# Delta-rule stage on eight cores: half-steps of a triangular inverse placed inside other matmul units, and key units in swapped banks

### What is the reference?

```
def delta(x, gates_w, gates_b, lr_w, lr_b, out_w, out_b):
    N, T, C = x.shape
    q, k, v = split(x @ gates_w + gates_b, 3, axis=-1)
    lr = x @ lr_w + lr_b
    k = k / norm(k, axis=-1, keepdims=True)
    K = tril(einsum('ntc,nsc->nts', k, k), k=-1)
    A = K + eye(T)
    u = solve_triangular(A, v, lower=True)
    score = einsum('nsk,ntk->nst', q, k)
    y = einsum('nst,ntv->nsv', score, lr * u)
    return y @ out_w + out_b
```

### What does the change do?

Each unit of G is issued in two parts, three quarters of its matmuls and then the last quarter, and the half-step of the next block's inverse stands between the two parts. On VectorE the half-step's operation stands ahead of the unit's addition to G instead of behind it. The eight key units of a block take the other bank: unit 0 goes to PX (before: PW), unit 1 to PW, and so on; unit 0 no longer waits for the last nb_MT, units 1 to 7 do.

```diff
--- before.py
+++ after.py
@@ -756,11 +756,12 @@
                 n = 8 * m + dk
                 pe.wait_ge(AT_IN[m % 2], 16 * (m // 2 + 1))
                 pe.wait_ge(S.wg_in0, 16)
-                pe.wait_ge(S.c_nMT, 6 * m)
                 pe.wait_ge(S.c_nM, 2 * m)
+                if dk >= 1:
+                    pe.wait_ge(S.c_nMT, 6 * m)
                 pe.wait_ge(S.c_kev, n - 1)
                 for ck in range(NCT):
-                    i = pe.e.matmul(WX[dk % 2][:, :], wg_s[:, C * ck + 128 * dk:C * ck + 128 * (dk + 1)],
+                    i = pe.e.matmul(WX[1 - dk % 2][:, :], wg_s[:, C * ck + 128 * dk:C * ck + 128 * (dk + 1)],
                                     AT[m % 2][:, 512 * ck:512 * (ck + 1)], start=(ck == 0), stop=(ck == NCT - 1))
                 i.then_inc(S.c_kmm, 1)
 
@@ -896,7 +897,8 @@
                                         ut[:, C * jj + 512 * h:C * jj + 512 * (h + 1)], start=(jj == 0), stop=(jj == 3))
                 i.then_inc(S.c_smm, 1)
 
-            def g_unit(m, ik):
+            def g_unit(m, ik, jjs):
+
                 if ik < 2:
                     pe.wait_ge(S.c_u, 4 * (m + 1))
                     pe.wait_ge(S.kh_in, 16 * (m + 1))
@@ -905,12 +907,13 @@
                         pe.wait_ge(S.c_sa, 8 * m + 7 + ik)
                 else:
                     pe.wait_ge(S.c_ga, 8 * m + ik - 1)
-                for jj in range(4):
+                for jj in jjs:
                     for h in range(2):
                         i = pe.e.matmul(AB[ik % 2][:, 512 * h:512 * (h + 1)],
                                         khat[:, 512 * ik + 128 * jj:512 * ik + 128 * (jj + 1)],
                                         wt[:, C * jj + 512 * h:C * jj + 512 * (h + 1)], start=(jj == 0), stop=(jj == 3))
-                i.then_inc(S.c_gmm, 1)
+                if jjs[-1] == 3:
+                    i.then_inc(S.c_gmm, 1)
 
 
             pe.wait_ge(S.a_krelu, 8 * NM)
@@ -971,9 +974,11 @@
                     for n in range(8):
                         v2_unit(pe, n)
                 for ik in range(NCT):
-                    g_unit(m, ik)
+                    g_unit(m, ik, range(3))
                     if nx:
                         step(m + 1, ik)
+                    g_unit(m, ik, range(3, 4))
+                    if nx:
                         if ik == 5:
                             off(m + 1, 0)
                         if ik == 7:
@@ -1105,10 +1110,10 @@
                 if nx:
                     a_ev(m + 1)
                 for ik in range(NCT):
-                    g_add(m, ik)
                     if nx:
                         step(m + 1, ik)
-                    else:
+                    g_add(m, ik)
+                    if not nx:
                         v2_ev(v, 8 + ik)
 
         def act_c(a, first):
@@ -1116,7 +1121,7 @@
                 n = 8 * m + dk
                 a.wait_ge(S.c_kmm, n + 1)
                 a.wait_ge(S.kh_in, 16 * (m - 1))
-                a.e.activation(out=KT[m % 2][:, 512 * dk:512 * (dk + 1)], in_=WX[dk % 2][:, :], func=AF.Identity,
+                a.e.activation(out=KT[m % 2][:, 512 * dk:512 * (dk + 1)], in_=WX[1 - dk % 2][:, :], func=AF.Identity,
                                bias=kb_c[:, dk:dk + 1]).then_inc(S.c_kev, 1)
 
             def lr_ev(m):
```

### What did one profiled run look like?

One profiled execution on the slowest core, in us unless ns is written; L12 is line 12 of the kernel. 1 busy time (PEld: TensorE's weight loads), 2 busy tenths in 40 slices (PEclk: granted clock), 3 DMA queues, 4 the chain that ended last, 5 costly groups with the idle time before them and its releaser, 6 DMA issues.

```text
span 3749.5 us, 46770 instructions; the slowest of 8 cores (3725.4 to 3749.5 us)
## 1 busy us (share of the span) xinstructions
PE 3348.1 (89%) x16594; PEld 1504.4 (40%) x16594; DVE 2099.6 (56%) x2915; ACT 1343.3 (36%) x1769; POOL 254.6 (7%) x140
## 2 busy tenths in 40 slices
PE   4697898898999999999998969899999999999997
PEld 1243343344444444444444423333333333333333
DVE  4777777663445445445444255555555565655554
ACT  3355455444333333333332123333333333333332
POOL 2307226000000000000000000000000000000000
PEclk9899999889999999999999979999999999999999
DMA  9567677636111211211216632322332222333321
GB/s 213 153 181 214 180 206 222 152 110 171 34 46 35 57 46 35 57 46 34 57 34 112 129 68 74 75 67 73 79 72 70 75 72 69 77 79 79 79 68 51
DMA packets 480740, 351.55 MB, mean 94 GB/s; under 512 B 405376, under 2 KB 405376, under 8 KB 480512
## 3 DMA queue, kind: packets, MB, share of 16 engines
q1 hardware_dynamic: 462928, 306.57, 32.4%
q0 software_dynamic: 16288, 41.95, 5.3%
q10 hardware_dynamic: 1296, 0.04, 0.0%
HBM read 181.78 MB, written 88.08 MB: 72 GB/s over the span
## 4 chain that ended last, share of the span: by engine, by line
PE 62%; DVE 18%; issue 11%; ACT 6%; DMA 2%; DVEq 0%; SPq 0%; ACTq 0%
PE PA L300 5%; PE PA L1407 5%; PE PB L309 5%; PE PX L1414 5%; PE PW L1414 4%; PE PB L1407 3%; PE PB L1488 3%; PE PA L1488 3%; PE PA L910 3%; PE PW L763 3%; PE PA L851 3%; PE PX L763 3%; PE PB L851 3%; DVE bnA L1546 3%; DVE xrT L381 2%
## 5 line engine op out<-in xcount | busy, mean ns | idle before, releaser
L300 PE MATMUL PA<-wr_s,xrT 128*128 128x512 bf16 x1024 | 257.1, 409 | 59.7 <-ACT r_sb L582 59.7
L309 PE MATMUL PB<-wv_s,kactT 128*128 128x512 bf16 x1024 | 246.3, 396 | 41.6 <-DVE x1b L420 32.2
L1407 PE MATMUL PA<-wr_s,xrT 128*128 128x512 bf16 x1024 | 241.5, 391 | 42.8 <-ACT r_sb L1741 38.3
L1618 DVE SCALAR_TENSOR_TENSOR r_sb<-PB,r_sb 128x1024 f32<-128x1024 f32 x64 | 78.3, 1223 | 350.5 <-PE PB L1407 293.1
L1407 PE MATMUL PB<-wv_s,kact 128*128 128x512 bf16 x1024 | 231.4, 379 | 0.0
L420 DVE SCALAR_TENSOR_TENSOR x1b<-PB,r_sb 128x1024 f32<-128x1024 f32 x64 | 78.3, 1224 | 213.4 <-PE PB L309 147.5
L300 PEld LDWEIGHTS PA<-wr_s,xrT 128*128 128x128 bf16 x1024 | 105.5, 104 | 202.6 <-issue 118.4
L309 PEld LDWEIGHTS PB<-wv_s,kactT 128*128 128x128 bf16 x1024 | 103.5, 101 | 174.4 <-issue 80.6
L1407 PEld LDWEIGHTS PA<-wr_s,xrT 128*128 128x128 bf16 x1024 | 101.6, 100 | 175.0 <-issue 64.1
L1157 ACT ACTIVATE S_b<-S_f 128x1024 bf16<-128x1024 f32 x120 | 126.8, 1057 | 120.4 <-DVE S_f L1049 111.5
L1407 PE MATMUL PA<-m_s,bt 128*128 128x512 bf16 x512 | 118.6, 386 | 47.2 <-DVE a1b L1534 45.6
(11 more groups left out here) (239 smaller groups left out, 6234.7 us busy)
## 6 DMA issues: line engine op xcount, KB each, us to landing
x0a<-X SPq DMA_DIRECT2D x64, 512.0 KB, 5.7
X1S<-x1b SPq DMA_DIRECT2D x64, 512.0 KB, 3.2
x1i<-X1S SPq DMA_DIRECT2D x64, 512.0 KB, 3.8
OUT<-x1i SPq DMA_DIRECT2D x64, 512.0 KB, 2.9
x0b<-X SPq DMA_DIRECT2D x15, 2048.0 KB, 12.7
A0N<-a0nb SPq DMA_DIRECT2D x64, 256.0 KB, 4.7
xtok<-A0N SPq DMA_DIRECT2D x16, 1024.0 KB, 5.8
pstg<-WG POOLq DMA_DIRECT2D x24, 512.0 KB, 5.5
```

The lines of the kernel that those rows point to most:

```text
L300: i = pe.e.matmul(PA[:, 512 * h:512 * (h + 1)], xr[:, 512 * ck + 128 * j:512 * ck + 128 * (j + 1)], wr_s[:, C * ck + 512 * h:C * ck + 512 ...
L309: i = pe.e.matmul(PB[:, 512 * h:512 * (h + 1)], kactT[:, 512 * dk + 128 * j:512 * dk + 128 * (j + 1)], wv_s[:, C * dk + 512 * h:C * dk + 5 ...
L1407: i = pe.e.matmul(bank[:, 512 * h:512 * (h + 1)], lhs[:, 512 * ck + 128 * j:512 * ck + 128 * (j + 1)], rhs[:, C * ck + 512 * h:C * ck + 51 ...
```

### What were the times without the change?

| what | value |
|---|---|
| time, median of 3 runs | 3746.74 us (3740.8 to 3752.54) |
| profiled execution: its time | 3751.14 us |
| profiled execution: span of the slowest core | 3749.5 us |
| spans of the eight cores | 3725.4 to 3749.5 us |
| TensorE busy, whole span | 3348.1 us (89%) |
| VectorE / ScalarE busy, whole span | 2099.6 us (56%) / 1343.3 us (36%) |
| chain that ended last | TensorE 62%, VectorE 18%, issue 11%, ScalarE 6%, DMA 2% |
| delta stage, 1100 to 1200 us: TensorE busy, granted clock | 97.82 us, 1.00 |
| same stretch: VectorE / ScalarE busy | 49.64 us / 35.72 us |

### Faster or slower?

About level: a run takes 0.32% less time than it did.

The kernel with the change takes 3732.86 us (median of 16 runs) against 3742.91 us before (16 runs); the ratio is 0.9968, with a 95% interval of 0.9953 to 0.9982, so 7 to 18 us faster. The profiled execution took 3733.51 us. Executions in which one die ran at a lower clock are left out of all ratios here, and the delta stage is read on cores whose granted clock there was 1.00.

What follows compares the result with a forecast made beforehand. TensorE was taken to set the pace at full clock, with only short waits to win. 14 x 1.0 + 15 x 0.5, about 22 us of 3746.74, gave 3725 us, range 3712 to 3741.

Steps and rivals of the forecast that it cites:

- about 1.0 us a block: First key unit: its wait for the last nb_MT costs 0.84 + 0.16 us a block, all won back in PX.
- net 0.5 us a block: G units with the half-steps moved inside: 1.36 us of waits won, less two growing waits, about 0.5 us a block.
- Each nb_Q wait costs 0.34: Odd half-steps in the G units: each wait for nb_Q costs 0.34 us, a block 1.36, all won back.
- Some 0.4 us new idle: Half-step 0 stands 0.43 us earlier, while nb_A ends just in time for its old place: some 0.4 us idle.
- About 0.45 more: Reads of S after the last sum of G: less work covers that sum, so about 0.45 us more wait.
- already 0.33 idle: Reads of S before the change: TensorE already idle 0.33 us until the last unit's sum of G releases them.
- The forecast's way to a slower kernel: Sums behind half-steps release PA, PB late; six units a block wait about 0.5 us, 45 us; about 3770 us; slower 0.04.
- Forecast in all were 22 us: Whole kernel: 14 x 1.0 us from key units plus 15 x 0.5 from G, about 22 us of 3746.74.
- faster by over 0.3%: Total time: the outcome given chance 0.76, against 0.20 for within 0.3% and 0.04 for slower.

### Why was the prediction right on the sign and too large in size?

The main cause of the gain is the bank of the first key unit. Before, that unit wrote PW, which ScalarE was still emptying into nb_MT, and it began 1.23 us behind the half-step ahead of it, where 0.22 is the distance without a wait. In PX it begins 0.22 us behind, in every block. The wait in the kernel before, on its core 7:

```profile
1156.56 0.39 PE L827 MATMUL PW<-nb_MT,nb_Q 128*128 128x128 bf16 x4
1157.05 0.60 ACT L1142 ACTIVATE nb_MT<-PW 128x512 bf16<-128x512 f32 x1 [3.04 <-PE PW L827]
1157.79 1.89 PE L763 MATMUL PW<-a0nT,wg_s 128*128 128x512 bf16 x8 [0.84 <-ACT nb_MT L1142]
```

With the swap of banks alone, 14 blocks took 986.1 us against 1000.1: 14.0 of the 15.9 us that the whole change takes out of the delta stage, and the ratio of that kernel was 0.9946 (0.9911 to 0.9982). The forecast of "about 1.0 us a block", 14 blocks, was exact. The Trainium skill, "PSUM — Partial Sum Buffer", section "PSUM bank collisions raise a hardware error", says that PSUM is to be guarded by semaphores by bank and quadrant, in the simple version by bank, and not by address. This case's trace agrees as far as it goes: with TensorE writing one bank from 1149.68 us and ScalarE reading the other from 1149.94 to 1150.54, neither held the other up.

Moving the half-steps into the G units was forecast to net 0.5 us a block. It nets 0.17: the stretch from the first G unit to the first read of S fell from 19.99 to 19.82 us, and with the half-steps moved alone 14 blocks took 998.1 us, 2.0 us less than before, at a ratio of 0.9994 (0.9980 to 1.0007). Point by point:

- "Each nb_Q wait costs 0.34", four a block, 1.36: right. The distances before an odd half-step were 2.08 us in the median where a unit takes 1.73; four of them are 1.40 us, and all four went. But the fourth stood where its going gave no time back (third point).
- "Some 0.4 us new idle" at half-step 0: right. It stands 0.43 us earlier in the program and starts at the same 1.73 us behind the first G unit, since nb_A comes out behind VectorE's sum of S. With nb_A made ahead of that sum it started at 1.29 us and 14 blocks lost another 6.0 us.
- "About 0.45 more" at the reads of S: this term was mis-sized, it came out at 0.80 us. The reads start 0.26 us behind the end of the last sum of G, before and after, so that sum sets their start: from the end of the last unit of G to the reads it is 1.81 us in both kernels. What TensorE has to do in those 1.81 us has shrunk, and not only by half-step 7, which now stands ahead of the unit's last quarter, with its 0.45 us. The fourth wait for nb_Q, 0.35 us ahead of that half-step, lay in the same stretch. The forecast counted it as won and left it out of what had run under the sum.

The usual block of the kernel before, in the timeline of its core 7, looks like this:

```profile
1218.67 1.22 DVE L1058 TENSOR_TENSOR G_f<-G_f,PB 128x1024 f32<-128x1024 f32 x1
1218.68 0.38 PE L823 MATMUL PX<-nb_Q,nb_MT 128*128 128x128 bf16 x4 [0.19 <-DVE nb_Q L1022]
1218.90 0.39 PE L827 MATMUL PW<-nb_MT,nb_Q 128*128 128x128 bf16 x4
1219.13 1.04 PE L837 MATMUL PU<-kT 128*128 128x256 bf16 x8
...
1220.14 1.89 PE L851 MATMUL PA<-S_b,kT 128*128 128x512 bf16 x8
```

The sum runs under half-step 7 and the off-diagonal unit (L837), and the reads start 1.02 us behind that unit's start in the median. That is 0.15 beyond the 0.87 us that it takes when nothing holds them, as measured with the first read released by its own bank's sum. After the change they start 1.82 us behind it, 0.95 beyond. So a block nets 1.40 - 0.43 - 0.80 = 0.17 us; or, with only the three waits that gave time back, 1.05 - 0.43 - 0.45, the same 0.17.

The forecast's "already 0.33 idle" was read from an unusual block. The view of waits of the kernel before counts such a wait once in its 15 blocks:

```profile
PE PA L851 <- DVE G_f L1058: 0.3, 1, 0.3
```

In that third block VectorE's last sum began 0.35 us late. This is not what made the term too small, since the same block lost the same 0.80 us: its reads started 1.37 us behind the off-diagonal unit before (1147.40 to 1148.77) and start 2.17 us behind it after, on core 1:

```profile
1118.71 1.04 PE L838 MATMUL PU<-kT 128*128 128x256 bf16 x8
1120.88 1.46 PE L852 MATMUL PA<-S_b,kT 128*128 128x512 bf16 x6 [1.13 <-DVE G_f L1063]
```

The forecast's way to a slower kernel, sums that hold PA and PB in the middle of the stretch, did not happen. After half-step 0, the units run at 3.90 us a pair, which is 2 x 1.73 + 2 x 0.22, with no idle at all.

Forecast in all were 22 us. With the sizes measured, the terms give 14 x 1.00 + 14 x 0.17, about 16.4 us, for 14 blocks; these show 15.9, since two of them didn't gain the 0.17: the stretch from the first G unit to the reads of S went from 19.70 to 19.75 us in the first block and from 19.99 to 20.18 in the sixth. The total moved by 10.1 us in the medians, and by 7 to 18 us by the ratio's interval: the stage's 15.9 us lie inside, so no loss elsewhere needs explaining. Nothing here shows one either: from the end of those 14 blocks to the end of the program, core 1 took 1779.9 us before and 1775.9 after, core 5 1776.6 and 1779.6. The forecast held faster by over 0.3% the likeliest: the ratio is 0.32% faster, and its interval, 0.18 to 0.47%, lies on both sides of that mark, so the total doesn't settle it.

### What carries over to other kernels?

A wait is worth its price only if nothing holds the engine right behind it: of the four waits here, one lay under another engine's sum that sets the next start anyway, and taking it out gave nothing. When an operation moves up, ask for each end whether its operand comes earlier too, and what used to run under the wait that follows: here four waits went, and two others took back 88% of it. And before a wait in one block's timeline is taken for the usual one, the view of waits tells how often it comes. A shared semaphore at the end of a stage is worth splitting by bank: releasing only the first read by the sum of its own bank took another 13.5 us out of the 14 blocks of the delta stage, nearly as much as the 15.9 us of the whole change.

### What did the runs show of the hardware that was not expected?

An operation on VectorE can start late though every semaphore that it waits for has counted up. On core 1, 118 of 120 sums of G began within 0.23 us of the last check of a semaphore that they waited for, and 2 began 0.40 us behind it. They are the same two before and after the change, the eighth sum of the third block and the sixth of the eleventh, so it goes by the place in the program and not by chance. The 0.33 us idle of the forecast stood behind such a sum.

The trace holds a hint at what it is. Counted among VectorE's instructions on core 1 before, checks of semaphores included, the two stand 768 apart; 128 behind the first an operation at 1240.63 us, and 256 behind the second a sum of S at 1892.45 us, start 0.40 us late too. A packet of 8192 bytes of an instruction queue (q14) starts 0.65 to 1.07 us behind the start of each of the four. Not every 128th instruction is late. This points to the loading of VectorE's own program, which no run here tried.
